# Float8 attention in a one-core decoder: another order of the work in a step, a start with two normalised groups instead of four, and weights scaled and centred by ScalarE

## The reference, cut to the stage that the change touches

`x` holds 2,048 tokens (16 batches of 128) of 256 values. The stage adds the result below to `x`, and normalises the sum.

## Time and profile before

| stretch of the trace, us | what it holds | TensorE busy | VectorE busy | ScalarE busy | GpSimd busy | granted clock |
|---|---|---|---|---|---|---|
| 1100 to 1130 | start of the stage | 3.12 | 24.71 | 5.48 | 23.20 | 0.50 |
| 1130 to 1158 | start of the stage | 12.58 | 17.44 | 8.99 | 20.79 | 0.62 |
| 1158 to 1230 | first steps | 44.51 | 34.50 | 38.12 | 47.98 | 0.74 |
| 1400 to 1600 | self steps | 163.35 | 153.00 | 126.45 | 0.00 | 0.89 |
| 1900 to 2100 | cross steps | 180.77 | 150.62 | 135.26 | 4.51 | 0.97 |
| 2100 to 2255 | cross steps, end | 148.22 | 116.36 | 113.22 | 2.24 | 1.00 |

### The profile page before, as it was taken

One profiled execution on the slowest core, in us unless ns is written; L12 is line 12 of the kernel. 1 busy time (PEld: TensorE's weight loads), 2 busy tenths in 40 slices (PEclk: granted clock), 3 DMA queues, 4 the chain that ended last, 5 costly groups with the idle time before them and its releaser, 6 DMA issues. The chain is left out here.

```text
span 4443.4 us, 47523 instructions
## 1 busy us (share of the span) xinstructions
PE 3492.1 (79%) x15206; PEld 2240.9 (50%) x15222; DVE 2620.1 (59%) x5643; ACT 1672.5 (38%) x4161; POOL 358.8 (8%) x434
## 2 busy tenths in 40 slices
PE   6771476665478888899989995577877889999998
PEld 4451342222356666666755552344454557555555
DVE  4558528888577777777753337776754634422322
ACT  3331122222466666666732212246633433111111
POOL 0000000000710003100000000000001012000000
PEclk8885687777689989999989997788987889899999
DMA  1000010000000001000010000000000020000000
GB/s 55 0 0 22 9 57 0 0 0 0 1 1 1 1 15 62 1 1 1 4 61 1 1 7 12 0 22 0 1 14 19 0 100 1 1 1 1 1 1 19
DMA packets 13051, 54.63 MB, mean 12 GB/s; under 512 B 4528, under 2 KB 6080, under 8 KB 10688
## 3 DMA queue, kind: packets, MB, share of 16 engines
q1 hardware_dynamic: 12720, 50.15, 3.1%
q10 hardware_dynamic: 144, 2.10, 0.1%
HBM read 50.14 MB, written 2.10 MB: 12 GB/s over the span
## 5 line engine op out<-in xcount | busy, mean ns | idle before, releaser
L594 PE MATMUL bank<-x_cols,arena 128*128 128x512 f32 x1408 | 641.3, 599 | 4.2 <-DVE arena L686 4.2
L690 DVE TENSOR_TENSOR arena<-arena,bank 128x512 f32<-128x512 f32 x176 | 121.2, 689 | 487.5 <-PE bank L603 487.2
L594 PEld LDWEIGHTS bank<-x_cols,arena 128*128 128x128 f32 x1408 | 267.8, 192 | 270.9 <-issue 258.6
L650 ACT ACTIVATE arena<-bank 128x512 f32<-128x512 f32 x176 | 104.9, 597 | 760.4 <-PE bank L594 760.4
L627 PE MATMUL bank<-arena 128*128 128x256 f32 x1408 | 332.3, 378 | 0.0
L3258 PE MATMUL bank<-arena,ones 128*128 128x512 f32 x384 | 223.6, 666 | 131.0 <-ACT arena L3417 128.7
L627 PEld LDWEIGHTS bank<-arena 128*128 128x128 f32 x1408 | 267.0, 190 | 90.4 <-issue 57.0
L3434 ACT ACTIVATE arena<-bank,arena 128x128 f32<-128x128 f32 x512 | 180.9, 365 | 274.1 <-DVE arena L3588 274.1
L1498 PE MATMUL bank<-arena,ident 128*128 128x512 f32 x256 | 170.9, 803 | 134.5 <-DVE arena L1648 134.4
L686 DVE TENSOR_TENSOR arena<-arena,bank 128x512 f32<-128x512 f32 x176 | 120.8, 686 | 150.2 <-PE bank L627 137.4
L3579 DVE SCALAR_TENSOR_TENSOR arena<-bank,arena 128x512 f32<-128x512 f32 x192 | 144.1, 751 | 41.8 <-ACT arena L3420 38.3
(11 more groups left out here) (460 smaller groups left out, 7969.4 us busy)
## 6 DMA issues: line engine op xcount, KB each, us to landing
arena<-in_L1x_self_qp SPq DMA_DIRECT2D x1, 4096.0 KB, 13.2
arena<-in_L1x_cross_qp SPq DMA_DIRECT2D x8, 512.0 KB, 3.5
arena<-in_L_wg SPq DMA_DIRECT2D x1, 3584.0 KB, 11.2
arena<-in_L_wu SPq DMA_DIRECT2D x1, 3584.0 KB, 20.3
arena<-in_L_wd SPq DMA_DIRECT2D x1, 3584.0 KB, 28.3
arena<-in_L_w SPq DMA_DIRECT2D x3, 768.0 KB, 5.7
x_rows<-in_x SPq DMA_DIRECT2D x1, 2048.0 KB, 13.0
arena<-in_ctx ACTq DMA_DIRECT2D x1, 2048.0 KB, 13.2
```

The source lines that it names most:

```text
L594: last = nc.tensor.matmul(c.bank[bank + q % 2][:, :], weight[:, k, lo:lo + P], c.xT[:, k, g * GT:(g + 1) * GT], start=k == 0, stop=k == DC ...
L690: nc.vector.tensor_tensor(h[:, q % 2, :], au[:, q % 2, :], c.bank[4][:, :], ALU.mult)\
```

```diff
+    rows_spare = c.room(room.at - 2 * DC * GT).take(GB, D)
...
+    def turned_at(n):
+
+        return (2 + (n - 1) // 2, (n - 1) % 2) if 1 <= n <= 4 else None
...
-            def scale(slot):
-                cross, kv = divmod(slot, KV)
-                if cross:
-                    pool.wait_ge(s["slot_loaded"], 16 * (2 * (kv + 1) + kv // 2 + 1))
-                last = ts(qp[:, kv, 1, :], qp[:, kv, 1, :], scales[:, 4:5], None, ALU.mult)
-                for k in range(DC):
-                    part = qp[:, kv, 0, k * PER * HD:(k + 1) * PER * HD]
-                    last = ts(part, part, fold[:, cross, k:k + 1], None, ALU.mult)
-                    if not cross:
-                        ts(wk[:, kv, k, :], wk[:, kv, k, :], fold[:, 2, k:k + 1], None, ALU.mult)
-                        part = wv[:, kv // 2, k, kv % 2, :]
-                        last = ts(part, part, fold[:, 3, k:k + 1], None, ALU.mult)
-                last.then_inc(s["scaled"], 1)
-
-            def centre(slot):
-                cross, kv = divmod(slot, KV)
-                means = sums[:, slot % 2, :, :]
-                pool.wait_ge(s["summed"], slot + 1)
-                link.after(ts(means, means, 1.0 / HD, None, ALU.mult))
-                q = qp[:, kv, 0, :].rearrange("p (k r d) -> p k r d", k=DC, r=PER)
-                for r in range(PER):
-                    tt(q[:, :, r, :], q[:, :, r, :], means[:, r, :].unsqueeze(2).to_broadcast([P, DC, HD]), ALU.subtract)
-                tt(wk[:, kv, :, :], wk[:, kv, :, :], means[:, PER, :].unsqueeze(2).to_broadcast([P, DC, HD]),
-                   ALU.subtract).then_inc(s["centred"], 1)
...
             deviation(0)
-            pool.wait_ge(s["fold_ready"], 1)
-            scale(0)
             deviation(1)
-            scale(1)
             deviation(2)
-            centre(0)
-            rest(0)
-            centre(1)
-            rest(1)
             deviation(3)
-            for slot in range(2, 2 * KV, 2):
-                for part in (scale, centre, rest):
-                    part(slot)
-                    part(slot + 1)
+            pool.wait_ge(s["slot_ready"], 2)
+            for slot in range(2, 2 * KV):
+                rest(slot)
...
             def turn_rows(g):
-                rows = (c.xs, c.xn)[g % 2]
+                rows = (c.xs, c.xn)[g]
                 pe.wait_ge(s["rows"], g + 1)
                 if g:
...
+            def turn_half(n):
+                g, k = turned_at(n)
+                pe.wait_ge(s["rows"], g + 1)
+                pe.wait_ge(s["v_copied"], n + 1)
+                for i in range(GB):
+                    last = nc.tensor.transpose(c.bank[3][:, i * P:(i + 1) * P], rows_spare[:, i, k * P:(k + 1) * P],
+                                               c.ident[:, :])
                 last.then_inc(s["cols_ps"], 1)
 
...
+                if turned_at(u - 1):
+                    pe.wait_ge(s["cols"], u + 1)
...
             turn_rows(0)
             proj(0, 0)
             proj(0, 1)
-            for g in range(1, NG):
-                turn_rows(g)
-            pe.wait_ge(s["cols"], NG)
+            turn_rows(1)
+            pe.wait_ge(s["cols"], 2)
             for n in range(UNITS + 2):
                 a, b, d = n < UNITS, 1 <= n <= UNITS, n >= 2
                 if a and n:
...
                     turn(n - 2, 1)
                 if a and n:
                     proj(n, 1)
+                if a:
+                    var(n, 0)
                 if b:
                     scores(n - 1, 0)
                 if d:
                     weigh(n - 2, 1)
                 if a:
-                    var(n, 0)
                     values(n)
                     var(n, 1)
+                    proj(n, 2)
                 if d:
                     project(n - 2, 0)
                 if b:
                     turn(n - 1, 0)
                 if a:
-                    proj(n, 2)
+                    var(n, 2)
                 if b:
                     scores(n - 1, 1)
                     weigh(n - 1, 0)
-                if a:
-                    var(n, 2)
                 if d:
                     project(n - 2, 1)
+                if turned_at(n):
+                    turn_half(n)
...
-            def round_weights(slot):
+            def copy_half(n):
+                g, k = turned_at(n)
+                act.wait_ge(s["cols_ps"], n + 2)
+                nc.scalar.activation(c.xT[:, k, g * GT:(g + 1) * GT], c.bank[3][:, :], ACT.Identity,
+                                     bias=ln_b[:, k:k + 1], scale=ln_w[:, k:k + 1]).then_inc(s["cols"], 1)
+
+            def make_weights(slot):
                 cross, kv = divmod(slot, KV)
-                act.wait_ge(s["centred"], slot + 1)
+                less = sums[:, slot % 2, :, :]
+                act.wait_ge(s["summed"], slot + 1)
+                for k in range(DC):
+                    for r in range(PER):
+                        part = qp[:, kv, 0, (k * PER + r) * HD:(k * PER + r + 1) * HD]
+                        nc.scalar.activation(part, part, ACT.Identity, bias=less[:, r, k:k + 1],
+                                             scale=fold[:, cross, k:k + 1])
+                    part = wk[:, kv, k, :]
+                    if cross:
+                        nc.scalar.activation(part, part, ACT.Identity, bias=less[:, PER, k:k + 1])
+                    else:
+                        nc.scalar.activation(part, part, ACT.Identity, bias=less[:, PER, k:k + 1],
+                                             scale=fold[:, 2, k:k + 1])
+                        part = wv[:, kv // 2, k, kv % 2, :]
+                        nc.scalar.activation(part, part, ACT.Copy, scale=fold[:, 3, k:k + 1])
+                nc.scalar.activation(qp[:, kv, 1, :], qp[:, kv, 1, :], ACT.Copy, scale=scales[:, 4:5])\
+                    .then_inc(s["scaled"], 1)
+                act.wait_ge(s["scaled"], slot + 1)
                 last = nc.scalar.activation(qp_high[:, kv, :, :], qp[:, kv, :, :], ACT.Copy)
                 if not cross:
                     nc.scalar.activation(k_high[:, kv, :, :], wk[:, kv, :, :], ACT.Copy)
...
             act.wait_ge(weights.loaded, weights.count)
+            make_weights(0)
+            make_weights(1)
             copy_rows(0)
-            round_weights(0)
             nc.scalar.preload_act_table_set("natural_log_exp_and_others")
             square(0, 0)
             square(0, 1)
             copy_rows(1)
-            round_weights(1)
-            copy_rows(2)
-            copy_rows(3)
+            make_weights(2)
             for n in range(UNITS + 2):
                 a, b, d = n < UNITS, 1 <= n <= UNITS, n >= 2
                 if a and n:
                     square(n, 0)
+                if turned_at(n - 1):
+                    copy_half(n - 1)
                 for k in range(2):
...
...
                     copy_turned(n - 2, 1)
                 if a and n:
                     square(n, 1)
+                if a:
+                    inverse_deviation(n, 0)
                 if b:
                     softmax(n - 1, 0)
                 if a:
-                    inverse_deviation(n, 0)
                     copy_values(n)
                     inverse_deviation(n, 1)
+                    square(n, 2)
                 if b:
                     copy_turned(n - 1, 0)
                 if a:
-                    add_bias(n, 0)
-                    square(n, 2)
+                    inverse_deviation(n, 2)
                 if b:
                     softmax(n - 1, 1)
                 if a:
-                    inverse_deviation(n, 2)
+                    add_bias(n, 0)
                     add_bias(n, 1)
-                if n == 0:
-                    round_weights(2)
-                    round_weights(3)
-                if 1 <= n < 5:
-                    round_weights(n + 3)
+                if n < 5:
+                    make_weights(n + 3)
                 if HALF - 3 <= n < HALF + 5:
-                    round_weights(n - HALF + 11)
+                    make_weights(n - HALF + 11)
...
             def normal_rows(g):
+                rows = (c.xs, c.xn, rows_spare, rows_spare)[g]
                 dve.wait_ge(s["stats"], g + 1)
                 dve.wait_ge(s["rstd"], g + 1)
-                if g >= 2:
-                    dve.wait_ge(s["cols_ps"], g - 1)
+                if g == 3:
+                    dve.wait_ge(s["cols_ps"], 4)
                 for i in range(GB):
-                    last = ts((c.xs, c.xn)[g % 2][:, i, :], c.x[:, g * GB + i, :], mv[:, g, i, 0:1],
-                              rstd[:, g, i:i + 1], ALU.subtract, ALU.mult)
+                    last = ts(rows[:, i, :], c.x[:, g * GB + i, :], mv[:, g, i, 0:1], rstd[:, g, i:i + 1],
+                              ALU.subtract, ALU.mult)
                 last.then_inc(s["rows"], 1)
 
             def sum_weights(slot):
-                kv = slot % KV
-                dve.wait_ge(s["scaled"], slot + 1)
+
```

(63 more changed lines are left out.)

## The result

The median of four executions is 4396.04 us (4390.31 to 4401.8), against 4448.79 us before (4442.01 to 4449.0). The ratio is 0.9885, 95% interval 0.9865 to 0.9905: faster by 0.95 to 1.35%. The profiled execution took 4401.54 us, 43.6 us under that of before, and this difference lies in the stage: from its first instruction to its last one it takes 1122.7 us instead of 1166.3 (1103.2 to 2269.5 us before), and the rest of the span is 3277.1 us in both.

What follows compares the result with a forecast made beforehand. The float8 attention was taken as a loop of TensorE, ScalarE and VectorE with short waits, its start and first steps hanging on GpSimd. Terms: -15 - 21 + 20 + 14 - 29 - 19 = -50 us, so 4399 us, range 4360 to 4436.

Steps and rivals of the forecast that it cites:

- The start: Up to the first `finish`: scaling and centring on ScalarE, first subtractions on VectorE, two groups turned later; about 15 us earlier.
- The first steps: VectorE's 21.1 us wait for GpSimd's scaling goes (-21); making slots on ScalarE costs 4 us in each of five steps (+20).
- The cross slots: Making eight cross slots on ScalarE adds some 2.4 us each, mostly felt: +14 us.
- The order in the self half: Deviation ahead of the softmax takes 0.6 us off 32 self steps: -19 us; steps that round columns stay with VectorE.
- The order in the cross half: Deviation ahead of the softmax, `finish` and outputs beside it, take 0.9 us off 32 cross steps: -29 us.
- the late second softmax: Second half of a step: its softmax now stands behind a deviation, which gives about 0.3 us back.
- The rival, 4478 us: ScalarE limits the loop, weights cost 5 us in 13 steps (+65), late softmax cancels the order: +29 us; slower given 0.08.

## Why the prediction was right in the time, and wrong in one large step

The kernel went from 4448.79 to 4396.04 us; 4399 us were forecast. The main cause of the gain is threefold: the stage's start became 17.2 us shorter (54.4 to 37.2 us), because the preparation of the weights left GpSimd and two of four groups left the start at once; the first steps (units 0 to 6 of 64; a unit is one head of one group of tokens) became 9.9 us shorter; and the self-attention steps between units 6 and 29 became 21.6 us shorter, 19.1 of them by the new order. The 26 plain and rounding steps of the cross half (units 37 to 63) gave nothing, +0.7 us.

That the sum came out is luck in good part. Laid on the same pieces, the forecast had -23 us for those 26 cross steps, which did not come. The start, the first steps, the self steps and the steps that make cross slots came out some 2, 5, 8 and 6 us better than their terms, which nearly made up for it.

**The start, -15 us forecast, -17.2 measured.** The size was right, though it was given whole, without terms. The reason was given as one list of things; the runs show two chains side by side, and that both had to be cut. With the weights back on GpSimd and the two groups still late, the first `finish` (VectorE's multiplication that ends the normalising of a projected head) came 50.6 us into the stage, as VectorE's sums waited 9.80 and 4.66 us for GpSimd. With the weights on ScalarE and all four groups ahead of the loop it came at 54.7 us, and at 54.6 with the third slot made earlier (some 51.8, by estimate, without the 2.8 us that GpSimd's subtractions then added to one normalising). With both changes it came at 37.2 us, and before at 54.4. Either one alone is worth under 4 us at the start.

**The first steps, -21 us for GpSimd and +20 us for ScalarE forecast, -9.9 us measured.** As a wait the charge was about right: after the change TensorE waits five times 4.1 to 5.0 us, 21.5 us in all, for squares that stand behind the making of a slot; a slot took ScalarE 5.2 us, 4.8 were forecast. What these waits cost the steps is not shown. Of the whole, 4.4 us come from moving the weights (125.1 us with them back on GpSimd, 120.7 in the new kernel) and 2.1 from the order (122.8 us with the old order of a step); the rest is not taken apart. The relief was taken from one line of the waits, VectorE's sums behind GpSimd (21.1 us), and had nothing for VectorE's work beside GpSimd's: in the first steps before, four instructions of VectorE took 2.59 to 2.72 us instead of 0.69 while a subtraction of GpSimd ran, and after the change one took 2.45 instead of 0.49.

**The cross slots, +14 us forecast, +1.8 measured.** The direction fits, the size was too large. With the new order, these eight steps took 144.7 us with the weights made on GpSimd and 154.3 on ScalarE, so that the move costs 9.6 us there. With the old order and the weights on ScalarE they took 154.3 us as well, against 152.5 before: what the order and the move do here does not add up, and no run says why.

**The order in the self half, -19 us forecast.** The size was about right: with the old order of a step put back, the self steps took 388.2 us and not 369.1, and the kernel 4416.22 us. The forecast spread it over all steps at 0.6 us and left the rounding steps to VectorE; that part was wrong. Two plain steps (units 9 and 10) took 28.2 us before and after, while six steps with three roundings (units 11 to 16) took 108.1 us before, 106.5 with the old order put back and 99.6 in the new kernel. With the roundings left out, the two orders differed by 1.6 us in time (4325.09 against 4323.46 us) and by 8.4 us in the self steps; so some 11 of the 19 us hang on the roundings, against the forecast's reading. Whether by VectorE's time or by TensorE's granted clock, which was 0.92 and 0.94 in the two orders with roundings and 1.00 in both without, stays open.

**The order in the cross half, -29 us forecast, +0.7 us measured. This step failed.** It took two lines of the list of waits, the normalising behind the softmax (54.7 us) and the variance behind the logarithm (38.9 us), and made of them 1.2 us off the first half of every step, less 0.3 us for the late second softmax. The lines shrank (the first to 34.6 us, the second left the head of the list), but the maximum now waits 78.9 us for the scores instead of 35.8. In a plain cross step the stretch from the third `finish` to the next first one became 2.4 us shorter, and the other two 1.9 and 0.9 us longer: 15.26 us instead of 14.88. The late softmax was under-priced: with only the second half of the step put back (softmax ahead of the third deviation, scores ahead of the third variance) a plain step fell to 14.80 us and the 26 steps from 411.2 to 399.2. But the larger error is the 1.2 us: even then a plain step is only 0.08 us under the 14.88 of before. What the order gains in the cross half lies at the roundings (units 43 to 45: 54.8 us before, 53.0 after, 51.4 with the second half put back) and in the last units, not in plain steps. Nor was TensorE full, though it is busy for 388.9 of the 411.2 us: with 21.2 us of its matmuls left out of the 26 cross steps they fell by 8.8 us only, and the transposition waited 12.8 us more for the normalising. Waits of pairs of engines could not price these steps.

**The rival, 4478 us, did not come.** Squares did wait behind the making of slots, as it had it, but the pieces with slots did not grow by its 65 us: the first steps became 9.9 us shorter and the eight cross ones 1.8 us longer. And the late softmax did not take back what the order gave in the self half.

The Trainium skill, in "ScalarE: Activation LUTs", section "What ACT_TABLE_LOAD costs", gives an activation with a bias per partition about 280 ns and 0.833 ns for a column, and 93 ns more for a scale per partition. By that a piece of 128 columns with both is estimated at 0.48 us, and the trace of the new kernel has 0.48 us for it: the page and the trace agree, and the forecast's 0.3 us was too low. Its "GPSIMD Engine Reference", section "3.1 Elementwise — side-by-side cycle accounting", has a two-operand addition of 2,048 elements 1.96 times as long on GpSimd as on VectorE. Here the subtraction of 1024 columns took 2.34 us on GpSimd before and 1.22 us on VectorE after, 1.92 times, close to the page's ratio at half its length.

## What to carry to other kernels

Where a start hangs on two chains of about the same length, shortening either shows nothing; look at what would end last if the first wait in the list were gone, before pricing the change. In a loop through several in-order engines, follow one step from a fixed instruction to the same one in the next step, through every engine: lines of the waits can shrink by tens of microseconds and come back behind another engine. Cut the gain by kinds of step before naming its cause: here plain steps gained nothing, and steps at the roundings up to 2.6 us each. An order that helps one half of a step is to be judged with the other half put back as well; here that half alone was worth 12 us in the cross steps, and cost 7.3 us in the steps that make cross slots. When work leaves an engine, look also at what ran slowly beside it: the list of waits does not show that.

## What the runs showed of the hardware that was not expected

VectorE's instructions could take several times as long while GpSimd ran beside them. From the start before:

```profile
1126.46 2.34 POOL L3186 TENSOR_TENSOR f_qp_low<-arena,f_qp_high 128x1024 fp32r<-128x1024 f32 x1 [1.78 <-ACT f_v_high L3402]
1126.57 2.37 DVE L3547 TENSOR_SCALAR arena<-arena 128x512 int16<-128x512 int16 x1
```

The second one takes 0.29 us elsewhere. The same four normalising instructions of VectorE (128 x 256 each) took 1.38 us together in most places, but 4.34 us once at the start before, and 4.14 us in the kernel with four groups first and the third slot made earlier; both times three subtractions of GpSimd (2.34, 0.77 and 0.77 us) ran beside them. In the ten traces of this case 86 instructions of VectorE in the stage took over 1 us longer than is usual for their kind, and each of them ran beside an instruction of GpSimd of over 1.5 us and ended within 0.6 us of its end. Not every kind is affected: beside the same subtractions and scalings, the sums kept their 0.69 us and the multiplications of `finish` their 0.75. In the stage's start this had added some 9 us to VectorE's work before, by a sum over its instructions, and nothing after.

In the kernel with less of TensorE's work the granted clock over the 26 cross steps was 0.98, as in the new kernel, so that the clock has no part in the difference of these steps.
